# Eight layers of a post-norm transformer on one core: zero products in TensorE's waits, weights loaded one layer ahead, two merged blocks, four projection slots

**Trace summary.** The page is one execution under the profiler, slowest core; times in us unless marked ns, Lnnn a source line. Parts: engine busy times, 40 slices in busy tenths (PEclk is TensorE's granted clock), DMA queues, the critical chain, the costliest instruction groups (busy, mean ns, idle before and its releaser), DMA issues. The chain is left out here.

```text
span 1870.2 us, 27151 instructions
## 1 busy us (share of the span) xinstructions
PE 1581.6 (85%) x9441; PEld 1288.6 (69%) x9441; DVE 1041.8 (56%) x2034; ACT 878.2 (47%) x1895; POOL 395.5 (21%) x377
## 2 busy tenths in 40 slices
PE   7589959999989789995688669679999999985866
PEld 6468846766769668884466446658888888874855
DVE  3554535365363534445477640457877888766354
ACT  3343324444453333333466413346666666658433
POOL 0034531011004054542735000301101100000400
PEclk9789979999999799997799867899999999988968
DMA  1151120000000353311345020000000000001010
GB/s 55 40 154 46 46 62 18 17 0 17 0 0 0 105 136 102 90 46 30 55 59 65 5 52 0 21 13 15 18 17 8 17 17 8 9 1 45 0 47 23
DMA packets 76092, 68.12 MB, mean 36 GB/s; under 512 B 32176, under 2 KB 67208, under 8 KB 76016
## 3 DMA queue, kind: packets, MB, share of 16 engines
q1 hardware_dynamic: 71312, 62.73, 12.6%
q0 software_dynamic: 4704, 4.40, 1.9%
HBM read 56.46 MB, written 1.21 MB: 31 GB/s over the span
## 5 line engine op out<-in xcount | busy, mean ns | idle before, releaser
L2115 ACT ACTIVATE diff_att_probs<-psum,diff_att_neg_max 128x512 f32<-128x512 f32 x256 | 174.7, 697 | 26.9 <-DVE diff_att_neg_max L2177 26.9
L2177 DVE TENSOR_REDUCE diff_att_neg_max<-psum 128x2 f32<-128x1024 f32 x128 | 153.1, 1217 | 24.3 <-PE psum L2015 24.3
L99 PE MATMUL psum<-fin_w_hi,fin_h_hi 128*128 128x256 f32 x352 | 108.7, 309 | 45.2 <-POOL fin_w_lo L266 45.2
L2036 PE MATMUL psum<-diff_att_v_tok,diff_att_mixed_t 128*128 128x128 f32 x1024 | 127.5, 279 | 0.8 <-ACT diff_att_mixed_t L2121 0.8
L2036 PEld LDWEIGHTS psum<-diff_att_v_tok,diff_att_mixed_t 128*128 128x128 f32 x1024 | 124.2, 195 | 4.4 <-issue 1.8
L99 PEld LDWEIGHTS psum<-fin_w_hi,fin_h_hi 128*128 128x128 f32 x352 | 74.9, 213 | 49.4 <-DVE fin_h_lo L278 49.4
L100 PE MATMUL psum<-fin_w_lo,fin_h_hi 128*128 128x256 f32 x352 | 106.4, 302 | 0.0
L101 PE MATMUL psum<-fin_w_hi,fin_h_lo 128*128 128x256 f32 x352 | 106.0, 301 | 0.0
L1175 ACT ACTIVATE gqa_probs<-psum,gqa_neg_max 128x128 f32<-128x128 f32 (+3 forms) x128 | 66.5, 525 | 70.7 <-DVE gqa_neg_max L1207 70.7
L1207 DVE TENSOR_REDUCE gqa_neg_max<-psum 128x1 f32<-128x128 f32 (+3 forms) x128 | 53.8, 482 | 82.3 <-PE psum L1125 81.2
L689 POOL TENSOR_TENSOR top_scaled<-top_scaled,top_wb 128x512 f32<-128x512 f32 x48 | 65.7, 1374 | 137.2 <-DVE top_scaled L668 87.4
(11 more groups left out here) (435 smaller groups left out, 4482.1 us busy)
## 6 DMA issues: line engine op xcount, KB each, us to landing
top_wb<-top_w_dram SPq DMA_DIRECT2D x16, 384.0 KB, 4.1
golden_wb<-golden_w_dram SPq DMA_DIRECT2D x8, 512.0 KB, 4.2
top_wb<-top_w_dram SPq DMA_DIRECT2D x16, 256.0 KB, 4.0
mla_att_k_feat<-mla_att_parts SPq DMA_DIRECT2D x56, 64.0 KB, 4.4
mla_att_q_own<-mla_att_parts POOLq DMA_DIRECT2D x112, 32.0 KB, 3.5
top_w_nat<-in_L_ffn_w SPq DMA_DIRECT2D x16, 192.0 KB, 3.0
top_w_nat<-in_L_ffn_v SPq DMA_DIRECT2D x16, 192.0 KB, 4.2
top_down_w<-in_L_ffn_w SPq DMA_DIRECT2D x1, 3072.0 KB, 13.5
```

The costliest lines, as they stand in the source:

```text
L99: nc.tensor.matmul(out, s_hi, m_hi, start=start, stop=False)
L2036: last = nc.tensor.matmul(bank[6][:, qt * P:(qt + 1) * P], mixed_t[:, u % 2, kt, qt * P:(qt + 1) * P], v_tok[:, slot, b * QT + kt, :], sta ...
L2115: last = nc.scalar.activation(probs[:, qt, m, :], bank[2 * (qt % 2) + m], ACT.Exp, bias=neg_max[:, qt, m:m + 1], accum_out=row_sum[:, qt, ...
L2177: nc.vector.tensor_reduce(neg_max[:, qt, :], psum[:, 2 * (qt % 2):2 * (qt % 2) + 2, :], AX.X, ALU.max, negate=True).then_inc(maxed, 1)
```

**Old kernel.**

- time, median of 3 runs: 1868.95 us (1864.26 to 1869.68)
- profiled execution: time, span: 1871.95 us, 1870.2 us
- PE busy: 1581.6 us, 85% of the span
- DVE, ACT, POOL busy: 1041.8, 878.2, 395.5 us
- moved by DMA: 68.12 MB, mean 36 GB/s

**Task.**

```
x = layernorm(x + L0_attn(x))   linear attention, 16 heads of 16
x = layernorm(x + L0_ffn(x))    "golden": 8 gated experts, weighed by a zone of the sigmoid of a router
x = layernorm(x + L1_attn(x))   grouped attention, 16 heads of 128 in 4 groups, causal
x = layernorm(x + L1_ffn(x))    top-8 of 32 gated experts of 96
x = layernorm(x + L2_attn(x))   latent attention, 16 heads of 16, rank 64, rotary halves
x = layernorm(x + L2_ffn(x))    4-bit up (1024x256) and down weights: (q - 7.5) * scale per 64, plus rank 16
x = layernorm(x + L3_attn(x))   differential attention: softmax1 - lam * softmax2, group norm per head, Wo
x = layernorm(x + L3_ffn(x))    ternary weights: clip(round(w / mean|w|), -1, 1), sigmoid(x1) * x2
```

**Patch.**

1. `keep_busy` issues n products of a bf16 tile of zeros, `blank`, by the identity, 128x512, into a bank that nobody reads then: 9 at the start of `finish_layer`, 10 in a closing after the second addition and 8 after its transposes (not in the 4-bit block's closing), 9 in the 4-bit block, 16 in diff_norm, 8 ahead of each of the ternary layer's three sums.
2. Classes `...Prefetch` hold the tiles that a layer needs first; the layer before issues their load on its SP, and golden's and the 4-bit block's POOL also do the first split of the next layer. Of the top-8 layer only the router is loaded ahead. The differential layer loads Wo in its attention block and keeps its lambda loads.
3. `finish_layer` has `min(nk, 4)` slots, no loops, h_hi and h_lo in halves of 512 tokens, w_hi ahead of h_hi, and its last two chunks interleaved by token tile.
4. fin4, the projection of latent attention, moves into the 4-bit layer's block; ACT subtracts 7.5, POOL multiplies by the scale; up-parts 2 and 3 stand ahead of job 4, the down-parts ahead of jobs 8 and 11.
5. fin6 moves into diff_norm, head by head: gn_weight is folded into Wo (ACT `w_hi`, POOL `w_scaled` and `w_lo`), gn_bias becomes a row `shift_row` that DVE sums over heads and two products by ones add at the end; ACT takes three of eight token tiles to normalise where it took two.

The diff, cut to these parts:

```diff
+def keep_busy(nc, env, bank, n):
+    for _ in range(n):
+        nc.tensor.matmul(bank, env.identb[:], env.blank[:], start=True, stop=True)
...
+            if waiting:
+                pe.wait_ge(self.added, 2)
+                keep_busy(self.nc, self.env, self.bank[0], 10)
             for half in range(2):
                 pe.wait_ge(self.normed, 2 * half + 2)
                 pe.wait_ge(self.normed_act, 2 * half + 2)
...
+            if waiting:
+                keep_busy(self.nc, self.env, self.env.bank[7], 8)
...
+        def wait_slot(eng, k):
+            if k >= SLOTS:
+                eng.wait_ge(used, k - SLOTS + 1)
...
-            def chunk(k, slot, first, last):
-                pe.wait_ge(h_split, k + 1)
+            keep_busy(nc, env, bank[0], 9)
+            for k in range(nk - 2):
                 if not exact_w:
                     pe.wait_ge(w_split, k + 1)
-                if last and slot == 0:
...
-                if not last:
-                    mm.then_inc(used, 1)
-            in_pairs(pe, nk, chunk)
+                    if t % 4 == 0:
+                        pe.wait_ge(h_split, 2 * k + t // 4 + 1)
+                    mm = product(k, t)
+                mm.then_inc(used, 1)
+            if not exact_w:
+                pe.wait_ge(w_split, nk)
+            for t in range(NT):
+                for k in (nk - 2, nk - 1):
+                    if t % 4 == 0:
+                        pe.wait_ge(h_split, 2 * (nk - 1) + t // 4 + 1 if k == nk - 1 else 2 * k + t // 4 + 1)
+                    mm = product(k, t)
+                mm.then_inc(projected, 1)
             close.tensor(pe)
...
+        sp.dma_start(self.t["wq_g"][:], wq[:, :, bass.ts(g, self.HPG * self.HD)]).then_inc(loaded, 16)
+        sp.dma_start(self.t["wk_g"][:], wkv[:, :, bass.ts(g, self.HD)]).then_inc(loaded, 16)
+        sp.dma_start(self.t["wv_g"][:], wkv[:, :, self.GROUPS * self.HD:][:, :, bass.ts(g, self.HD)]).then_inc(loaded, 16)
...
+    def split(self, pool, g=0):
+        nc, t, rounded = self.nc, self.t, self.sem["w_rounded"]
...
+            pool.wait_ge(self.sem["zeroed"], 1)
+        pool.wait_ge(self.sem["w_loaded"], g * 48 + 48)
+        for n in "kq":
+            raw = t[f"w{n}_g"]
+            nc.gpsimd.tensor_tensor(t[f"w{n}_hi"][:], raw[:], t["zeros"][:].to_broadcast([P, DC, raw.shape[2]]), ALU.add).then_inc(rounded, 1)
+        for i, n in enumerate("kq"):
+            pool.wait_ge(rounded, g * 2 + (i + 1))
+            nc.gpsimd.tensor_tensor(t[f"w{n}_lo"][:], t[f"w{n}_g"][:], t[f"w{n}_hi"][:].bitcast(F32), ALU.subtract).then_inc(self.sem["w_split"], 1)
...
+            if nxt:
+                nxt.split(pool)
...
+                if nxt:
+                    nxt.load(sp)
...
-                pool.wait_ge(small_loaded, 6 * 16)
+                nc.gpsimd.memset(zeros[:], 0.0).then_inc(cleared, 1)
+                for c in range(DC):
+                    pool.wait_ge(wo_high, c + 1)
+                    nc.gpsimd.tensor_tensor(wo_lo[:, c], wo_t[:, c], wo_hi[:, c].bitcast(F32), ALU.subtract).then_inc(wo_split, 1)
+                for i, (nat, scale, blocks) in enumerate(((up_nat, up_scale, HC * D // BLOCK), (down_nat, down_scale, DC * H // BLOCK))):
+                    pool.wait_ge(centred, i + 1)
+                    whole = flat(nat).rearrange("p (k e) -> p k e", e=BLOCK)
+                    nc.gpsimd.tensor_tensor(whole, whole, flat(scale).unsqueeze(2).to_broadcast([P, blocks, BLOCK]),
+                                            ALU.mult).then_inc(dequantised, 1)
+                pool.wait_ge(bias_loaded, 16)
...
+                if nxt:
+                    nxt.split(pool)
...
+                pe.wait_ge(cleared, 1)
+                for b in range(4, 8):
+                    nc.tensor.matmul(bank[b], env.identb[:], zeros[:], start=True, stop=False)
+                keep_busy(nc, env, bank[0], 9)
+                for c in range(DC):
+                    pe.wait_ge(ctx_split, c + 1)
+                    pe.wait_ge(wo_split, c + 1)
+                for t in range(NT):
+                    tok = slice(t * P, (t + 1) * P)
+                    for c in range(DC):
+                        last = product3(nc, acc(t), (ctx_hi[:, c, tok], ctx_lo[:, c, tok]), (wo_hi[:, c], wo_lo[:, c]), start=False,
+                                        stop=t % 2 == 1 and c == DC - 1)
+                    if t % 2:
+                        last.then_inc(projected, 1)
...
+                pe.wait_ge(at_read, 4)
+                pe.wait_ge(dequantised, 1)
+                up_part(0)
+                up_part(1)
+                close.tensor(pe, waiting=False)
+                for j, (hc, half) in enumerate(jobs):
+                    unit, cols = slice(hc * P, (hc + 1) * P), slice(half * HALF, (half + 1) * HALF)
+                    if j == UP_SECOND:
+                        up_part(2)
+                        up_part(3)
+                    if j == DOWN_FIRST:
+                        pe.wait_ge(dequantised, 2)
+                        down_part(0)
+                        down_part(1)
+                    if j == DOWN_SECOND:
+                        down_part(2)
+                        down_part(3)
+                    if j == 0:
+                        pe.wait_ge(up_split, 2)
+                        pe.wait_ge(close.low_made, 2)
+                    if j == 8:
...
+                nc.scalar.activation(flat(up_nat), flat(up_q), ACT.Copy, bias=-7.5).then_inc(centred, 1)
...
+                def shift(h):
+                    if h:
+                        dve.wait_ge(shift_summed, h)
+                    nc.vector.scalar_tensor_tensor(shift_row[:, h % 2], wo[:, h], gn[:, 1, h:h + 1], shift_row[:, 1 - h % 2], ALU.mult,
+                                                   ALU.add).then_inc(shift_summed, 1)
...
+                    pool.wait_ge(w_high, h + 1)
+                    nc.gpsimd.tensor_tensor(w_scaled[:, h % 2], wo[:, h], gn[:, 0, h:h + 1].to_broadcast([P, D]), ALU.mult).then_inc(w_multiplied, 1)
+                    pool.wait_ge(w_multiplied, h + 1)
+                    nc.gpsimd.tensor_tensor(w_lo[:, h], w_scaled[:, h % 2], w_hi[:, h].bitcast(F32), ALU.subtract).then_inc(w_split, 1)
...
+                def product(h, t):
+                    tok = slice(t * P, (t + 1) * P)
+                    return product3(nc, acc(t), (h_hi[:, h % 2, tok], h_lo[:, h % 2, tok]), (w_hi[:, h], w_lo[:, h]), start=False, stop=False)
+                keep_busy(nc, env, bank[0], 16)
+                transposes(0)
+                for h in range(HEADS):
+                    if h + 1 < HEADS:
+                        transposes(h + 1)
+                    pe.wait_ge(h_low, 2 * h + 2)
+                    pe.wait_ge(w_split, h + 1)
+                    if h < HEADS - 2:
+                        for t in range(NT):
+                            last = product(h, t)
+                        last.then_inc(used, 1)
+                pe.wait_ge(shift_low, 1)
+                for t in range(NT):
+                    for h in range(HEADS - 2, HEADS):
+                        product(h, t)
+                    nc.tensor.matmul(acc(t), ones[:], shift_hi[:], start=False, stop=False)
+                    last = nc.tensor.matmul(acc(t), ones[:], shift_lo[:], start=False, stop=t % 2 == 1)
+                    if t % 2:
+                        last.then_inc(acc_made, 1)
+                close.tensor(pe)
...
+                def weights(h):
+                    nc.scalar.activation(w_hi[:, h], wo[:, h], ACT.Copy, scale=gn[:, 0, h:h + 1]).then_inc(w_high, 1)
...
+                    keep_busy(nc, env, bank[0], 8)
```

More of the change, by code:

```diff
@@ L1750, in _, with four_bit_ffn @@
                 context(PAIRS - 1)
[L1752 to L1756 removed]
+def four_bit_ffn(nc, env, pre, nxt):
     bank, x_tok, ident, src = env.bank, env.x_tok, env.ident, env.src
```

693 lines of the change are left out of this document (419 added, 274 removed).

**After the run.** New time over old: 0.9435, so faster.

The changed kernel takes 1761.72 us (median of 4 runs, 1758.49 to 1765.89), the kernel before in the same session 1867.87 (4 runs, 1864.26 to 1869.68). The ratio is 0.9435, 95% interval 0.941 to 0.946. The forecast was 1755, with a range of 1725 to 1795. The profiled execution took 1758.49 us with a span of 1756.7, so 113.5 us of span are gone; the mean granted clock rose from 0.915 to 0.955.

A forecast was written before the change was run, and what follows sets the result against it. Losses were put between the long stages: PE waiting for loads or splits, its lower clock, and finish_layer's two slots. Terms summed to 116 us off 1871.95, giving 1756, rounded down to 1755 for the median; range 1725 to 1795.

The forecast's parts named there:

- the forecast's 3 us for the closings: Layer closings: zero products put transposes and next first products at the upper clock; -5 to +5 us, taken as +3.
- latent attention's start: PE need not wait for DMA, but VectorE's 6.88 us v_pad clearing becomes the late thing; 3 us (0 to 5).
- projection and 4-bit layer: One block instead of 94.4 us one behind another, first job about 1097, end about 1138; 24 us (15 to 33).
- diff_norm with projection, ternary, last, closing: Merged diff_norm 24 us at 3.9 a head, PE setting the pace; ternary loads 5; last projection 6; plus closing.
- Golden's term: Golden layer: weights are there at the barrier, so PE's 8.8 us idle time goes; 9 us (6 to 11).
- One sign of being wrong: Differential attention's stage longer than 469 us, or top-8's routing weights landing later and its experts with them.
- two slots starving PE: finish_layer's projections: two slots starve PE; four, unrolled, were to gain 12, 9, 3.5 and 6 us in four projections.
- The wait of 10.2 us for POOL's low part: Projection after grouped attention, kernel before: PE waited 10.2 us in 8 waits for POOL's w_lo.
- rival A: Merged blocks: DVE and POOL block each other, shift row waiting; 13 us plus some 5 in 4-bit, about 1773; chance 0.22.
- B: Rival: zero products do not lift the clock, so transposes and first products stay at 0.50; 33 us, 1788; chance 0.13.
- C: Rival: more gain, 4-bit parts at upper clock, latent attention's start not held by DVE, closings gain; 1737; chance 0.12.
- D: Rival: more PE activity lowers the granted clock in the long differential attention stage; at 0.75, 1899 us; chance 0.03.

The follow-up runs named there:

- the old order and two slots: Changed kernel with two slots in finish_layer instead of four, and ScalarE's high copy of the activations ahead of the weights': 1769.31 us, ratio 0.9442.
- the faster version: Changed kernel with latent attention's VectorE copies ahead of v_pad's clearing and lambda loaded one layer ahead: 1749.62 us; without any zero product 1754.37.

**Why the prediction was right, and where its terms were not.**

The time was right because the waits at the layer boundaries were right. The terms, each against the distance between the same instructions in the two traces, with the forecast's 3 us for the closings spread evenly over the six:

| Term | forecast | measured |
|---|---|---|
| first projection, closing | 3.5 + 0.5 | 3.5 |
| golden, closing | 9 + 0.5 | 6.0 |
| grouped attention's start | 12 | 12.3 |
| projection after it, closing | 12 + 0.5 | 12.9 |
| top-8, closing | 2.5 + 0.5 | 2.1 |
| latent attention's start | 3 | 3.0 |
| projection and 4-bit layer | 24 | 25.7 |
| its projection, differential attention's start, closing | 9 + 3 + 0.5 | 11.2 |
| differential attention's loop | 0 | 0.5 |
| diff_norm with projection, ternary, last, closing | 24 + 5 + 6 + 0.5 | 36.3 |
| sum | 116 | 113.5 |

*Loads ahead.* Right in mechanism and, but for golden, in size; loading golden and grouped attention in their own layers again costs 13 us and brings the old wait back. Golden's term was mis-sized. The step that failed is "PE's idle time, 8.8 us, goes". PE's first expert product did come 8.3 us earlier counted from SyncE's first load of the layer (89.30 - 80.28 against 101.05 - 83.74), and PE's idle time there did fall, from 8.8 to 1.4 us. But POOL's first scaling waits for the routing weights' way through memory, and came only 6.5 us earlier (113.17 - 80.28 against 123.09 - 83.74): what came late next was not PE. The rows, two of the kernel before and one of the changed kernel:

```profile
101.05 0.77 PE L99 MATMUL psum<-x_hi,golden_w_hi 128*128 128x512 f32 x1
...
123.09 2.55 POOL L689 TENSOR_TENSOR golden_scaled<-golden_scaled,golden_wb 128x512 f32<-128x512 f32 x2 [19.43 <-DMA golden_wb<-golden_w_dram]
```
```profile
113.17 2.55 POOL L892 TENSOR_TENSOR golden_scaled<-golden_scaled,golden_wb 128x512 f32<-128x512 f32 x2 [17.50 <-DMA golden_wb<-golden_w_dram]
```

Latent attention held at VectorE's clearing and differential attention at lambda, as the steps had it; moving the two away gave 9.6 us by the medians (6.7 in the profiles) and 2.5. One sign of being wrong came by half: POOL's first scaling of the top-8 layer stands 0.5 us later, counted from the layer's first load (624.34 - 593.61 against 658.50 - 628.25); the term still came to 2.1 of its 2.5.

*The projections.* The sums of products at full clock were right (47.00 and 25.00 us of unbroken work). The reason given, two slots starving PE, was a smaller part: two slots with everything else new cost 6.8 us of 30.5. The first projection had two slots before and after, so its 3.5 us came as forecast for another reason: without the zero products golden's first load starts 1.8 us later (82.06 against 80.28), about half of it; the rest is open. The sizes came right because they were worked out from where the work ends up, unbroken at full clock, and not from what had held it up. The larger part was not separated fully. The wait of 10.2 us for POOL's low part had POOL's 1.49 us behind it, 0.75 more than the 0.74 that it takes where POOL goes first; with the old order and two slots that wait is 3.2 us and the medians show no loss from the order. What remains, unrolling and halved activations among it, was not tried alone, and its cause stays open.

*4-bit layer.* Right step by step: the first job was put at about 1097 in the old times, which is 1057.2 after the 39.8 us gained up to the last context of latent attention; it came at 1055.16. Two up-parts took 7.0 us for the 8.3 at the lower level. The granted clock was 0.50 in 1046 to 1050, 1.00 in 1052 to 1054 while PE was nearly idle (0.19 of 2.00 us), and 0.50 again in 1056 to 1060 under the first jobs.

*diff_norm.* Heads follow each other 3.74 us apart, for the 3.9 of the forecast, and PE sets the pace as forecast:

```profile
1628.00:1670.00 42.00, 42.00 (x362) 42.00 (x361) 41.16 (x89) 27.71 (x63) 14.74 (x22) 1.00 0.01 2
```

PE is busy for all of these 42 us at 1.00, with VectorE, 41.16, all but level. Two terms inside were wrong and cost nothing, since neither set the pace. By line, the changed kernel's groups of the whole stretch:

```profile
L2509 DVE TENSOR_SCALAR diff_ctx_tok<-diff_ctx_tok,diff_norm_mean,diff_norm_var 128x128 f32<-128x128 f32 x80 | 33.6, 485 | 0.0
...
L2551 POOL TENSOR_TENSOR diff_norm_w_lo<-diff_norm_w_scaled,diff_norm_w_hi 128x256 fp32r<-128x256 f32 x16 | 11.6, 727 | 1.3
L2549 POOL TENSOR_TENSOR diff_norm_w_scaled<-diff_wo,diff_gn 128x256 f32<-128x256 f32 x16 | 10.0, 622 | 34.6 <-ACT diff_norm_w_hi L2612 34.6
```

POOL's two operations take 0.62 + 0.73 = 1.35 us a head, not 3.0: the 1.495 was the price of a collision. VectorE's normalisations take 33.6/80 = 0.42 us each, not 0.257. This is rival A's mechanism, in another place than it named. The first head, and one from the middle:

```profile
1620.40 0.75 DVE L2516 SCALAR_TENSOR_TENSOR diff_norm_shift_row<-diff_wo,diff_gn,diff_norm_shift_row 128x256 f32<-128x256 f32 x1
1621.07 1.10 DVE L2509 TENSOR_SCALAR diff_ctx_tok<-diff_ctx_tok,diff_norm_mean,diff_norm_var 128x128 f32<-128x128 f32 x4
...
1642.51 0.47 DVE L2516 SCALAR_TENSOR_TENSOR diff_norm_shift_row<-diff_wo,diff_gn,diff_norm_shift_row 128x256 f32<-128x256 f32 x1
1642.90 2.23 DVE L2509 TENSOR_SCALAR diff_ctx_tok<-diff_ctx_tok,diff_norm_mean,diff_norm_var 128x128 f32<-128x128 f32 x5
1643.37 0.61 POOL L2549 TENSOR_TENSOR diff_norm_w_scaled<-diff_wo,diff_gn 128x256 f32<-128x256 f32 x1 [2.32 <-ACT diff_norm_w_hi L2612]
1644.06 0.73 POOL L2551 TENSOR_TENSOR diff_norm_w_lo<-diff_norm_w_scaled,diff_norm_w_hi 128x256 fp32r<-128x256 f32 x1
```

Five normalisations take 2.23 us where POOL works beside them: two take 0.65 and 0.88, the other three 0.34. Four take 1.10 (1.4 for five) where POOL works only at their end. The shift row, which A named, runs in 0.47 while POOL is idle, and took 0.75 in the first head, with POOL at work. The price was 0.8 to 0.9 us a head of room that PE did not need, so A's 18 us did not come. What the prediction quoted of the Trainium skill, "SBUF — State Buffer", section "Who interferes with whom", was too short: the section also counts tensor_scalar, with one SBUF input, where it runs in a mode that uses two ports, and the normalisation is a tensor_scalar. The rows agree that it is slowed; its mode no row shows.

*The rivals.* B: wrong by its price. Zero products lift the clock where they stand, but the kernel without them is within 1 us of the one with them by the medians; on the faster version they are worth 4.8 us, a leaning, and alone in the kernel before 8. The forecast had put on them the 3 us of the closings and a part of the first projection's 3.5, too little for the total to hang on. C: part of it was there to be had, by moving the clearing and lambda. D: differential attention's stage was 467.30 us at 0.98, and from its first to its last maximum both traces have 434.1 us; refuted.

**What to carry to other kernels.**

Read a duration together with what the neighbouring engine did in that moment: a price taken from a collision overstates an operation that will run alone, and one taken alone understates it. When a load is moved ahead, look for the next instruction in the same place that is late, above all a large clearing that stands first on its engine; moving it may give more than the load did. Work that only keeps TensorE busy has to be judged by the whole kernel, since a clock lifted in one stage can be low in the next.

**What was not expected of the hardware.**

- POOL's 128x256 subtraction takes 0.73 to 0.74 us where POOL goes first and ends 0.58 to 0.61 us after VectorE's two-input subtraction when that began first: 1.09 to 1.49 us. Normalisations on VectorE that take 0.34 us take 0.65 and 0.88 beside POOL's work.
- Nine products that do no work, ahead of the first projection, lifted its clock from 0.56 to 1.00; with all 193 in the kernel the 4-bit parts ran at 0.62 in place of 1.00. Over the kernel they are worth 0.5 us in one version and 4.8 in another by the medians, both within what these runs can tell; each pair of profiled executions differs by 5.8 us of span.
- With the same program the time spreads from 1735.73 to 1754.65 us and the mean granted clock from 0.952 to 0.967 (six runs of the version with twelve products before the jobs): the longest run has the lowest clock.
